# Latent attention with value matmuls in two groups of six key tiles, maxima of three banks at a time, and batches written out

### What does this kernel compute?

```python
q_hk = (hidden_q @ Wq.T).reshape(b, s, H, K)              # b=16, s=56, H=16, K=128
q_big = jnp.einsum('bshk,hkq->bshq', q_hk, w_kc_q)
kv_rope = kv_c * cos[None] + _rotate_half(kv_c) * sin[None]   # 1500 x 64 per batch
q_r = jnp.einsum('bshq,hqr->bhsr', q_big, W_qr)
k_r = jnp.einsum('bld,hdr->bhlr', kv_rope, W_kr)
scores = jnp.einsum('bhsr,bhlr->bhsl', q_r, k_r)
attn = jax.nn.softmax(scores, axis=-1)
ctx_c = jnp.einsum('bhsl,bld->bhsd', attn, kv_rope)
ctx_lat = jnp.einsum('bhsd,hkd->bshk', ctx_c, w_kc_kv)
out = ctx_lat.reshape(b, s, H * K) @ Wo.T
```

### What does the change do?

`attend` is rewritten. The loop is written out for 16 batches. Value matmuls of a batch stand in two groups of six tiles, the totals of the batch before just ahead of the first group; there are eight probability buffers. The three maxima matmuls of a query group are made together and reduced by one instruction over 3 x 500 columns, seven times a batch; the single set of three banks is filled again once that reduction is done. The row of maxima and the totals go to the score banks; ScalarE copies the totals to SBUF ahead of the reciprocal. Queries are read in place, not loaded per batch, and keys have three buffers. GpSimd adds nine tiles and VectorE two (before, eight and three).

```diff
-        k_all = [sb(f"k_all{i}", [P, L], F32R) for i in (0, 1)]
+        k_all = [sb(f"k_all{i}", [P, L], F32R) for i in range(3)]
-        q_all = [sb(f"q_all{i}", [P, NQ], F32R) for i in (0, 1)]
-        prob = sb("prob", [KP, 4, NQ])
+        own = sb("prob", [KP, NP - KT, NQ])
+        prob = [own[:, i, :] for i in range(NP - KT)] + [net.hT[0:KP, i, :] for i in range(KT)]
...
+            def maxima(b, j):
...
+                if NM * b + j:
+                    pe.wait_ge(max_done, NM * b + j)
+                for c in range(3):
+                    last = nc.tensor.matmul(ps_max[:, c, 0:MC], net.q[:, b, j * P:(j + 1) * P],
+                                            k_all[b % 3][:, c * MC:(c + 1) * MC], start=True, stop=True)
+                last.then_inc(max_mm, 1)
...
+            def max_row(b):
...
+                pe.wait_ge(max_done, NM * (b + 1))
...
+            def values(b, first):
+                for t in range(first, first + 6):
+                    pe.wait_ge(exp_done, tiles(b, t))
...
-            def batch(b, par, nth, more, first=False):
...
+            for b in range(B):
+                scores(b, 0)
+                maxima(b + 1, 1)
+                scores(b, 1)
+                scores(b, 2)
+                maxima(b + 1, 2)
+                scores(b, 3)
+                scores(b, 4)
+                maxima(b + 1, 3)
+                scores(b, 5)
+                scores(b, 6)
+                maxima(b + 1, 4)
+                if b:
+                    totals(b - 1)
+                values(b, 0)
+                scores(b, 7)
+                maxima(b + 1, 5)
+                scores(b, 8)
+                scores(b, 9)
+                maxima(b + 1, 6)
+                scores(b, 10)
+                scores(b, 11)
+                maxima(b + 2, 0)
+                max_row(b + 1)
+                values(b, 6)
+            totals(B - 1)
...
+            def take_totals(b):
+                act.wait_ge(total_mm, b + 1)
+                if b:
+                    act.wait_ge(inv_done, b)
+                nc.scalar.activation(tot[:], ps_s[:, 1, 0, 0:CH], ACT.Copy).then_inc(tot_done, 1)
...
-                for n in range(TT * 3):
...
-                    nc.vector.tensor_reduce(part_max[:, n // 3, n % 3:n % 3 + 1], ps_max[:, n % 3, 0:MC], AX.X,
-                                            ALU.max).then_inc(max_done, 1)
...
+            def maximum(b, j):
...
+                dve.wait_ge(max_mm, NM * b + j + 1)
+                nc.vector.tensor_reduce(neg_max[b % 2][:, j:j + 1], ps_max[:, :, 0:MC], AX.XY, ALU.max,
+                                        negate=True).then_inc(max_done, 1)
...
+            for j in range(NM):
+                maximum(0, j)
+            maximum(1, 0)
+            for b in range(B):
+                for j in (1, 2, 3):
+                    maximum(b + 1, j)
+                if b:
+                    invert(b - 1)
+                for j in (4, 5):
+                    maximum(b + 1, j)
+                if b:
+                    divide(b - 1)
+                maximum(b + 1, 6)
+                maximum(b + 2, 0)
                 for k in range(KD):
+                    t = KA + 1 + k
+                    dve.wait_ge(exp_done, tiles(b, t))
...
+                    nc.vector.tensor_tensor(total[b % 2][:], total[b % 2][:], prob[(TL * b + t) % NP],
+                                            ALU.add).then_inc(dve_added, 1)
```

More of the change, by code:

```diff
@@ L711, in attend @@
         sb, ps, sem = phase_tools(net, ctx, tag)
-        k_all = [sb(f"k_all{i}", [P, L], F32R) for i in (0, 1)]
-        k_low = [sb(f"k_low{i}", [DC + 1, L], F32R) for i in (0, 1)]
+        NP, NM, TL = 8, TT, NK
+        k_all = [sb(f"k_all{i}", [P, L], F32R) for i in range(3)]
+        k_low = [net.h_low[:].rearrange("p k n -> p (k n)")[0:DC + 1, 0:L], sb("k_low", [DC + 1, L], F32R)[:]]
         kv = [sb(f"kv{i}", [KP, NK, DC]) for i in (0, 1)]
-        q_all = [sb(f"q_all{i}", [P, NQ], F32R) for i in (0, 1)]
-        q_max = [sb(f"q_max{i}", [DC + 1, NQ], F32R) for i in (0, 1)]
-        part_max = sb("part_max", [P, TT, 3])
+        q_max = [net.h_high[0:DC + 1, i, :] for i in (0, 1)]
         neg_max = [sb(f"neg_max{i}", [P, TT], F32R) for i in (0, 1)]
@@ L721, in attend @@
         raw = [sb(f"raw{i}", [P, CH]) for i in (0, 1)]
-        inv = sb("inv", [P, CH])
-        prob = sb("prob", [KP, 4, NQ])
+        tot, inv = sb("tot", [P, CH]), sb("inv", [P, CH])
+        own = sb("prob", [KP, NP - KT, NQ])
+        prob = [own[:, i, :] for i in range(NP - KT)] + [net.hT[0:KP, i, :] for i in range(KT)]
         ps_s = ps("ps_s", [P, 2, 2, 512])
@@ L726, in attend @@
         ps_v = ps("ps_v", [P, 512])
-        max_in = [sem("max_in0"), sem("max_in1")]
+        k_in = [sem(f"k_in{i}") for i in range(3)]
         rest_in = [sem("rest_in0"), sem("rest_in1")]
@@ L736, in attend @@
         max_done = sem("max_done")
-        neg_done = sem("neg_done")
         row_mm = sem("row_mm")
@@ L740, in attend @@
         total_mm = sem("total_mm")
+        tot_done = sem("tot_done")
         inv_done = sem("inv_done")
@@ L744, in attend, with tiles @@
         block = ctx.enter_context(nc.Block())
[L745 to L750, removed]
+        KD = 2
+        KA = TL - KD - 1
+        def tiles(b, t):
+            return TL * b + t + 1
         @block.sync
         def _(sp):
[L754 to L777, removed]
+            def load_keys(b):
+                sp.dma_start(k_all[b % 3][0:DC].bitcast(F32), net.kv_high[b]).then_inc(k_in[b % 3], 16)
+                sp.dma_start(k_all[b % 3][DC:P].bitcast(F32), net.kv_high[b]).then_inc(k_in[b % 3], 16)
@@ new lines, in load_low, with load_values @@
+            def load_low(b):
+                sp.dma_start(k_low[b % 2][0:DC].bitcast(F32), net.kv_low[b]).then_inc(rest_in[b % 2], 16)
+                sp.dma_start(q_max[b % 2][0:DC].bitcast(F32), net.q[0:DC, b, :].bitcast(F32)).then_inc(rest_in[b % 2], 16)
+            def load_values(b):
+                sp.dma_start(kv[b % 2][:], net.kv_rows[b]).then_inc(rest_in[b % 2], 16)
+            load_keys(0)
+            for b in (0, 1):
+                load_low(b)
+                load_values(b)
+                load_keys(b + 1)
@@ L779, in _ @@
+            for b in range(2, B):
+                sp.wait_ge(score_mm, TL * (b - 1))
+                load_low(b)
+                if b + 1 < B:
+                    load_keys(b + 1)
+                sp.wait_ge(pv_mm, TL * (b - 1))
+                load_values(b)
         @block.tensor
         def _(pe):
[L781 to L787, removed]
@@ L789, in max_row @@
-            def max_row(b, par):
-                pe.wait_ge(neg_done, b + 2)
+            def maxima(b, j):
+                if b >= B:
+                    return
+                if j == 0:
+                    pe.wait_ge(k_in[b % 3], 32 * (b // 3 + 1))
+                if NM * b + j:
[4 more added lines that the diff above has]
+                last.then_inc(max_mm, 1)
@@ L792, in max_row @@
+            def max_row(b):
+                if b >= B:
+                    return
+                pe.wait_ge(max_done, NM * (b + 1))
+                if b:
+                    pe.wait_ge(exp_done, tiles(b - 1, TL - 2))
                 for j in range(TT):
-                    last = nc.tensor.matmul(ps_max[0:1, j // 4, (j % 4) * P:(j % 4 + 1) * P], neg_max[par][:, j:j + 1],
+                    last = nc.tensor.matmul(ps_s[0:1, 0, j // 4, (j % 4) * P:(j % 4 + 1) * P], neg_max[b % 2][:, j:j + 1],
@@ L794, in max_row, with scores @@
                                             net.ident_r[:], start=True, stop=True)
                 last.then_inc(row_mm, 1)
-            def scores(b, par, t):
-                pe.wait_ge(exp_done, NK * b + t + 1)
+            def scores(b, t):
+                if t == 0:
+                    pe.wait_ge(rest_in[b % 2], 48 * (b // 2 + 1))
+                    pe.wait_ge(row_done, b + 1)
+                if tiles(b, t) > 2:
+                    pe.wait_ge(exp_done, tiles(b, t) - 2)
+                if t == 7 and b:
+                    pe.wait_ge(tot_done, b)
@@ L800, in scores @@
                 for c in (0, 1):
-                    nc.tensor.matmul(ps_s[0:KP, t % 2, c, 0:CH], k_all[par][:, t * KP:(t + 1) * KP],
-                                     q_all[par][:, c * CH:(c + 1) * CH], start=True, stop=False)
+                    nc.tensor.matmul(ps_s[0:KP, t % 2, c, 0:CH], k_all[b % 3][:, t * KP:(t + 1) * KP],
+                                     net.q[:, b, c * CH:(c + 1) * CH], start=True, stop=False)
                 for c in (0, 1):
-                    last = nc.tensor.matmul(ps_s[0:KP, t % 2, c, 0:CH], k_low[par][:, t * KP:(t + 1) * KP],
-                                            q_max[par][:, c * CH:(c + 1) * CH], start=False, stop=True)
+                    last = nc.tensor.matmul(ps_s[0:KP, t % 2, c, 0:CH], k_low[b % 2][:, t * KP:(t + 1) * KP],
```

(152 more changed lines are left out.)

### What does the profiler show before the change?

The page is one execution under the profiler, slowest core; times in us unless marked ns, Lnnn a source line. Parts: engine busy times, 40 slices in busy tenths (PEclk is TensorE's granted clock), DMA queues, the critical chain, the costliest instruction groups (busy, mean ns, idle before and its releaser), DMA issues. The chain is left out here.

```text
span 2801.8 us, 40574 instructions
## 1 busy us (share of the span) xinstructions
PE 2480.1 (89%) x12167; PEld 1681.6 (60%) x12167; DVE 1684.3 (60%) x2558; ACT 1021.7 (36%) x1445; POOL 1151.9 (41%) x680
## 2 busy tenths in 40 slices
PE   5658999998699979979999987897797999999888
PEld 4545555555599966645555556666664555555568
DVE  4545777775444447757777755443476677767534
ACT  2433444443245422224444431132321344434335
POOL 1214565654033324546565640001254456555413
PEclk8767999999799989979999997657898899999979
DMA  4663232321244432042323210001311332332123
GB/s 128 188 175 86 71 88 74 85 65 33 55 119 112 119 82 57 13 93 66 90 69 87 72 38 10 30 30 53 91 53 25 74 90 69 85 74 64 32 66 113
DMA packets 154830, 211.98 MB, mean 76 GB/s; under 512 B 70858, under 2 KB 116068, under 8 KB 154756
## 3 DMA queue, kind: packets, MB, share of 16 engines
q1 hardware_dynamic: 154756, 211.06, 29.0%
HBM read 154.64 MB, written 19.66 MB: 62 GB/s over the span
## 5 line engine op out<-in xcount | busy, mean ns | idle before, releaser
L907 DVE TENSOR_REDUCE L_part_max<-L_ps_max 128x1 f32<-128x500 f32 x1008 | 623.8, 672 | 295.2 <-PE L_ps_max L786 279.2
L885 ACT ACTIVATE L_prob<-L_ps_s 125x896 f32<-125x896 f32 x576 | 519.0, 918 | 647.0 <-PE L_ps_s L804 541.3
L956 POOL TENSOR_TENSOR L_total<-L_total,L_prob 125x896 f32<-125x896 f32 x336 | 717.2, 2134 | 73.1 <-ACT L_prob L885 48.2
L814 PE MATMUL L_ps_v<-L_prob,L_kv 125*64 125x448 f32 x2304 | 505.0, 560 | 0.0
L786 PE MATMUL L_ps_max<-L_k_all,L_q_all 128*128 128x500 f32 x1008 | 353.0, 434 | 80.1 <-DMA L_q_all<-L_q 80.0
L801 PE MATMUL L_ps_s<-L_q_all,L_k_all 128*125 128x448 f32 x1152 | 349.6, 385 | 3.1 <-issue 3.1
L804 PE MATMUL L_ps_s<-L_q_max,L_k_low 65*125 65x448 f32 x1152 | 334.1, 371 | 0.0
L786 PEld LDWEIGHTS L_ps_max<-L_k_all,L_q_all 128*128 128x128 f32 x1008 | 187.1, 196 | 227.6 <-DVE L_part_max L907 107.3
L956 POOL TENSOR_TENSOR L_total<-L_prob 125x896 f32<-125x896 f32 x48 | 101.2, 2108 | 520.0 <-ACT L_prob L885 520.0
L801 PEld LDWEIGHTS L_ps_s<-L_q_all,L_k_all 128*125 128x125 f32 x1152 | 205.2, 189 | 133.7 <-ACT L_prob L885 71.9
L814 PEld LDWEIGHTS L_ps_v<-L_prob,L_kv 125*64 125x64 f32 x2304 | 142.0, 138 | 228.9 <-issue 160.9
(11 more groups left out here) (397 smaller groups left out, 3845.9 us busy)
## 6 DMA issues: line engine op xcount, KB each, us to landing
L_k_all<-kv_high SPq DMA_DIRECT2D x96, 375.0 KB, 5.0
L_q_all<-L_q SPq DMA_DIRECT2D x48, 448.0 KB, 6.4
L_k_low<-kv_low SPq DMA_DIRECT2D x48, 375.0 KB
L_kv<-kv_rows SPq DMA_DIRECT2D x48, 375.0 KB
L0f_gate<-gates SPq DMA_DIRECT2D x72, 224.0 KB, 3.6
L_q_max<-L_q SPq DMA_DIRECT2D x48, 224.0 KB
L3f_gate<-gates SPq DMA_DIRECT2D x16, 448.0 KB, 3.7
rope_raw<-in_ctx SPq DMA_DIRECT2D x16, 375.0 KB
```

The costliest lines, as they stand in the source:

```text
L814: last = nc.tensor.matmul(ps_v[c * DC:(c + 1) * DC, 0:CH], kv[par][:, t, :], prob[:, t % 4, c * CH:(c + 1) * CH], start=(t == 0), stop=(t ...
L885: nc.scalar.activation(prob[:, t % 4, :].rearrange("p (c q) -> p c q", c=2), ps_s[0:KP, t % 2, :, 0:CH], ACT.Exp).then_inc(exp_done, 1)
L907: nc.vector.tensor_reduce(part_max[:, n // 3, n % 3:n % 3 + 1], ps_max[:, n % 3, 0:MC], AX.X, ALU.max).then_inc(max_done, 1)
L956: nc.gpsimd.tensor_tensor(total[par][:], prob[:, 0, :] if t == 1 else total[par][:], prob[:, t % 4, :], ALU.add).then_inc(pool_added, 2 if ...
```

### What were the times without the change?

| | |
|---|---|
| time, median of 3 runs | 2796.38 us (2785.46 to 2803.86) |
| span of the profiled execution | 2801.8 us |
| PE busy | 2480.1 us, 89% |
| DVE busy | 1684.3 us, 60% |
| ACT busy | 1021.7 us, 36% |
| POOL busy | 1151.9 us, 41% |
| PE busy from 420 to 560 us (steady attention) | 136.45 of 140 us, granted clock 1.00 |

### What did the forecast say?

TensorE was taken to bound a steady batch before, VectorE's longer chain to make it 28.5 us after. Steady batches +24, stage starts +18, last batches about -6: 2796 + 36 = 2832 us, range 2735 to 2870.

### Did it help?

Run time stayed within half a per cent, up by 0.25%.

The kernel took 2805.93 us (median of 20 runs, 2801.15 to 2812.97) against 2799.03 us before (20 runs). The ratio is 1.0025, with a 95% interval of 1.0015 to 1.0036: slower by a quarter of a per cent. The profiled execution spans 2806.6 us against 2801.8.

What follows compares the result with a forecast made beforehand.

Steps and rivals of the forecast that it cites:

- the batches: 45 steady batches of the attention stages: +0.5 us in each, +24 us in all.
- the stage starts: At three stage starts, seven serial cycles of 2.75 us replace 21 reductions at 0.62: +6 us each, +18.
- the last batches: Batches at the end of the attention stages, without maxima: they give back about 6 us.
- a cycle of matmuls, reduction and hand-over: Three maxima banks as one unit: matmuls 0.95 us, one 1500-column reduction about 1.7, with hand-overs 2.75 us.
- The saving by TensorE alone: Steady batch: fewer value groups lose about 2.2 us less, the query wait (0.6) goes; near 25.3 us by TensorE.
- the edge of a group: Value matmuls in a batch: an estimated 0.4 us lost at the edges of each of six groups.
- the 2.2 us taken off for the groups: Value matmuls in a batch: two groups, one joined to the totals, lose about 2.2 us less than six.
- +0.5 us in each of 45 steady batches: Steady attention batches: each longer by 0.5 us after the change, +24 us together.
- The batch after: Steady batch of the changed kernel: 9.7, 6.4, 6.5 and 5.9 us along VectorE's order, 28.5 us in all.
- 9.7 us to the fourth maxima: First part of a steady batch after the change, following VectorE's order: about 9.7 us up to the fourth maxima.
- The stretch that holds the division: Second half of a steady batch, from first values to the last maxima, division ahead of the seventh reduction: 6.5 us.
- The batch before: Steady batch of the unchanged kernel: bound by TensorE with hardly a gap, 457.77 to 485.73, 27.96 us.

### Why the forecast had the direction by luck, and not the size

The forecast was 2832 us, 36 us over the kernel before; the measured difference is 7 us, and the time lies inside the range of 2735 to 2870 us. Part of this is luck. In the profiled executions the batches gave about -33 us (forecast +24), the stage starts +23 (+18) and the last batches +8.5 (-6), together -1.1 us; another 5.9 us stand outside the attention stages, for which nothing was forecast. The largest term had the wrong sign, and the misses cancel in part. Nor can the 5.9 us be put down to the change: outside these stages the program is the same in the two kernels and the four variants measured here, and their profiled executions took 1351.4 to 1364.0 us there.

**The main cause of the near tie.** One part of the change, handing over three PSUM banks of maxima as one unit, costs about as much as the rest saves, because TensorE then waits for VectorE. With the hand-over put back to single banks and everything else kept, the kernel took 2684.21 us, 0.9604 of the time before, against 1.0025 for the whole change: the hand-over costs about 118 us, and the rest saves about 111. With single banks most steady batches fell from 27.80 to 25.5 us, and the start of each stage (first key load to the end of the first batch) took 47.0 to 48.4 us instead of 60.4 to 61.0. VectorE's reductions took longer in that kernel (616.6 us in all against 574.8), so its total work is not what binds. Cutting the reduction to one bank of three gave the same 25.5 us a batch (2679.69 us): without VectorE's waits TensorE sets the pace, 3 us under the mean batch before (28.52 us). The step of the forecast that put a cycle of matmuls, reduction and hand-over at 2.75 us was right to the hundredth: sets start at 467.69 and 470.44.

**The saving by TensorE alone** was put at a batch near 25.3 us; 25.5 was measured once the waits were gone. Of this, the value groups are worth 1.37 us a batch: with the reduction cut to one bank of three, going back to six groups of two cost 54.7 us in all (2734.43 against 2679.69). I had put the edge of a group at 0.4 us; it is 0.34. The numbers given for the 0.4 show only 0.13 of it (1.65 us that a group of eight matmuls holds TensorE, less eight at 0.19), and the 2.2 us taken off for the groups is more than five such edges, the one at the totals included (2.0).

**The step that failed: +0.5 us in each of 45 steady batches.** It was the difference of two mis-sized numbers, and -0.72 us a batch was measured (27.80 less 28.52).

The batch after was put at 28.5 us and is 27.80. Read by its words, the forecast had the end of the first value matmuls at 16.1 us and the end of the batch 12.4 us later; in a steady batch (461.35 to 489.12) they came at 15.39 us (476.74) and 12.38 us later. So the 0.7 us lies in the first half. Its three cycles of 2.75 us took 8.17 us (462.27 to 470.44), but 9.7 us to the fourth maxima leaves 1.45 us ahead of the first, and these started 0.92 us into the batch. In the second half the division was put at 1.77 us, its mean before, and takes 1.27, so it ends only 0.19 us after the matmuls that the next reduction reads (480.31, 0.94 us long) and hardly delays it. The stretch that holds the division was right all the same, 6.47 us against 6.5; what made up for the 0.5 us stays open.

The batch before was put at 27.96 us, read from one batch; the mean of 42 is 28.52. TensorE waited for the query load by very different lengths, and behind seven waits of 1.4 to 2.1 us it ran for some us at half clock (batches of 30.5 to 32.3 us). One batch near the middle stood for a population that had a tail. That such a fall of the clock costs by itself is seen in the kernel before, where two batches waited 1.67 us: the one with the fall took 30.53 us, the one without 28.96. With the next keys loaded about 2 us too late in each batch (2965.52 us in all) it fell in 38 of 39 batches, and these grew by 3.3 to 5.4 us; the one without the fall grew by 1.8.

**The stage starts** were put at +18 us and are +23: seven serial sets take 3.43 us each, not 2.75, because TensorE runs there at a granted clock of 0.50, and the earlier start of the first maxima (by 3.7, 2.0 and 1.5 us; the queries are no longer loaded) pays for a part. **The last batches** were to give back 6 us; they cost about 8.5 instead. The last batch takes 22.54 us against 21.68, and from its values to the next stage 10.0 us against 8.1. In the first stage these 1.9 us are 0.56 us by which the matmuls of the totals start later, 0.77 us by which they take longer (1.76 us at a granted clock of 0.50, against 0.99), and 0.59 us for the extra copy of the totals (0.54 us) and its hand-over.

Left open: why the two profiled executions differ by 5.9 us outside the attention stages. Beside the value groups the change saves about 1.6 us a batch (28.52 less 25.5 less 1.37). About 1.0 us of this is the wait for the queries and the clock behind it: the nine batches before in which TensorE waited 0.3 us or less for them took 27.52 us in the mean. The other 0.6 is put down to the totals joined to the values by argument, not by a run of its own.

### What carries over to other kernels?

Fewer, larger instructions on an engine that is not the bottleneck can slow the one that is: the three-bank reduction cut VectorE's work and made TensorE wait 2.3 us a batch, because no bank was given back before the whole unit was read. Where two engines pass a buffer back and forth and there is one set of it, sum the cycle (write, read, two hand-overs) and set it against the time until the writer wants the buffer again. And take the time per iteration from all iterations: the tail, here batches of 30 to 32 us, can be as large as the effect under study.

### What did the runs show of the hardware?

A short wait of TensorE amid busy work can be followed by a fall of the granted clock: in the longest batch of the kernel before, behind a wait of 2.04 us for the query load, it was 0.62 and then 0.53 over the next stretches, so near the lower of the two levels, 1.2 GHz. The length of the wait alone does not decide it. In the kernel before, seven waits of 1.44 to 2.11 us were followed by a fall and one of 1.67 us was not; with the keys loaded too late, one of 2.12 us was not. In the kernel after, waits between maxima, where sets came 2.75 us apart with matmuls in between, left the clock at 1.00 for three stretches of 385 us.

The division, two fp32 inputs in SBUF, takes 0.62 us when GpSimd is idle. Where a GpSimd addition is under way it ends about 0.5 us behind that addition, whenever it began: 465.60 behind 465.12 before, 481.44 behind 480.95 after, so the same instruction reads as 1.87 and 1.27 us, and the next addition is the longer one (2.31 us against 2.10). With single banks handed over, where the two began within 0.06 us of each other, either the division took 2.55 to 2.58 us or the addition about 2.6 and the division 0.61. In the kernel after:

```profile
478.85 2.10 POOL L971 TENSOR_TENSOR L_total<-L_total,net_hT 125x896 f32<-125x896 f32 x1 [0.44 <-ACT net_hT L891]
480.17 1.27 DVE L931 TENSOR_TENSOR net_cT<-L_raw,L_inv 128x448 f32<-128x448 f32 x1
481.09 2.31 POOL L971 TENSOR_TENSOR L_total<-L_total,L_prob 125x896 f32<-125x896 f32 x1
```

The Trainium skill, page "SBUF — State Buffer", section "Who interferes with whom", says that a VectorE instruction with two SBUF inputs contends with a GpSimd instruction that reads SBUF, and that the later of the two waits until the first is done. These rows agree. A mean duration of such an instruction is thus a property of the schedule, and does not carry over to another one.
